# A two-layer graph attention kernel: triangle product, weight sums and loads issued in another order

## The chip, the cores and the metric

The kernel runs on one core of a Trainium2 chip. The metric is the device time of one execution in microseconds (us). The core has TensorE (PE in the profile, with its weight loads as PEld), VectorE (DVE), ScalarE (ACT), GpSimd (POOL) and SyncE (SP), which here only issues DMAs. Each engine runs its own list of instructions in order, and waits on semaphores for the others.

## The reference

The input x is 128 graphs of 64 rows and 768 columns, adj is 128 x 64 x 64 of zeros and ones.

```python
h = jnp.maximum(_layernorm(x, axis=-1), 0.0)
for l in range(2):
    m_left  = jnp.einsum('bsh,oh->bso', h, W_left[l])
    m_right = jnp.einsum('bsh,oh->bso', h, W_right[l])
    u_left  = jnp.einsum('bih,bjh->bij', h, m_left) / temper
    u_right = jnp.einsum('bih,bjh->bij', h, m_right) / temper
    u = u_left * adj_tri + u_left * diag_mask + u_right * jnp.swapaxes(adj_tri, 1, 2)
    delta_exp_u = jnp.exp(u) * adj
    attention = delta_exp_u / (jnp.sum(delta_exp_u, axis=2, keepdims=True) + 1e-10)
    h_lin = jnp.einsum('bsh,oh->bso', h, W_lin[l]) + b_lin[l]
    ctx = jnp.matmul(attention, h_lin)
    h = jax.nn.relu(_layer_norm(ctx, ln_a[l], ln_b[l]))
return x + h    # the x of the input, once
```

adj_tri is the part of adj above the diagonal. So the scores come from one matrix on one side of the diagonal and from the other on the other side, and the product with a constant triangle picks them.

## The kernel before

**Units.** The 8192 rows are cut into 16 groups of 512 rows (8 graphs). A unit is one group in one layer, so there are 32: units 0 to 15 are layer 0, units 16 to 31 layer 1. In a unit PE computes M (768 columns for each side, in three jobs of 256 columns, called jobs 0 to 2), the values V = h W_lin (two jobs, 3 and 4), the scores from h and M after each job (`scores`), and the context of the unit before (`context`, four tiles, put between the products of M). While PE does so, ACT, DVE and POOL prepare the rows of the next unit in two pairs of tiles.

**Two halves of 16 bits.** Each operand is split in a high part in f16 (ACT, `hi`, `h_hi`, `m_high`, `v_high`) and the rest in f16 (DVE `lo`, `m_low`, `v_low`; POOL `h_lo`), and each product is three matmuls. A product of two halves of a matrix is done with seven products in place of eight. For this the weights and h need sums and differences of their blocks: `h_sum` on POOL for h, `own_weight_sums` on DVE or `weight_sums` on POOL for the weights, four instructions for a chunk.

**Plain units.** Units 0 and 16 are the first of their layer. There the sums of the weights do not exist yet, so these units use eight products of plain blocks (`m_block`, `v_block`), and the weights are split while the unit runs. On ACT these units have their own lists, `first_unit` and `second_unit`, and so on DVE. A layer has nine chunks of weights: 0 to 8 in layer 0 (0 to 5 for M, two to a job, 6 to 8 for V) and 9 to 17 in layer 1. A chunk is loaded by SP (`load_chunk`, two DMAs of 384 KB), its blocks are split (steps 0, 1 and B12), its sums are made in place, and these are split (steps 2 and 3, `weight_hi(c, 1)` and `weight_lo(c, 1)`). `W_ORDER` is the order of these splits, the same on both engines; a wait for a split is a wait for its place in it. Each chunk has a slot of memory, and `load_chunk` waits until the chunk that had the slot is fully split: chunks 11, 13 and 15 follow each other in one slot (`res`), and 10, 12, 14 and 16 in another (a part of `hop`).

**h on its way.** Rows are loaded to xr by `load_rows`, normalized (DVE `x_stats`, POOL `x_pow`, DVE `x_shift`, ACT `relu`; layer 1 needs only the relu), split into eight pieces (A11, A12, A21, A22 of the rows and S1 to S4 of their sums), and each piece is transposed by a DMA from `ring`, which has three places, to `hop`. `load_rows` of the second pair waits for the pieces of the first. In unit 1 SP holds the transposes of pieces S2 and S1 until chunks 7 and 8 are fully split, since these pieces land where the chunks lie.

**The triangle.** `tri_mask` (POOL) multiplies the mask of the unit, which `load_adj` brings, by a constant triangle. `masked` on DVE uses it after the last scores. `c_stats`, `c_center`, `c_affine` (DVE, with `c_pow` on POOL) normalize the context of the unit before; `next_context(n, i)` on PE waits for `c_center` of tile i - 1.

The order of the work is written out by hand in these lists; nothing else decides it.

## Time and profile before

| | us |
|---|---|
| median of 3 runs | 2377.1 |
| the runs | 2376.76 to 2383.31 |
| the profiled execution | 2380.22 |
| its span in the trace | 2378.5 |

| engine | busy us | share of the span |
|---|---|---|
| PE | 2291.2 | 96% |
| DVE | 1780.3 | 75% |
| POOL | 936.8 | 39% |
| ACT | 921.0 | 39% |

The profiled execution is 1.7 us longer than its span and 3.1 us longer than the median. The ends of matmuls are modelled, so that a busy PE is not a PE at its peak; but a row in which PE is idle says what ended the idle time. In a row of the timeline the first number is the start in us from the start of the span, the second the duration.

### The profile page before, as it was taken

Reading aid. Unit: us, or ns where it says so; the run is one execution under the profiler, and the core shown is the slowest. Engines: PE = TensorE matmul, PEld = TensorE weight load, DVE = VectorE, ACT = ScalarE, POOL = GpSimd, SP = SyncE. Lnnn points to the kernel's source line nnn. Section 1 sums busy time; section 2 is a strip of 40 time slices with the busy share of each in tenths; the row PEclk is TensorE's granted clock in tenths of the full one; section 3 lists DMA queues with packets and bytes.
Section 4 is the critical chain, followed back from the end, with each engine's and each line's share of the span. In section 5 each row is a group of like instructions: output and inputs, shape, how many; then the busy total and the mean of one; then the engine's idle time right before and its main releaser. Section 6 shows DMA issues by size and latency. Waiting matters only on the chain.

```text
span 2378.5 us, 53532 instructions
## 1 busy us (share of the span) xinstructions
PE 2291.2 (96%) x21712; PEld 1817.9 (76%) x21712; DVE 1780.3 (75%) x3320; ACT 921.0 (39%) x1721; POOL 936.8 (39%) x988
## 2 busy tenths in 40 slices
PE   4989999999999999999998999999999999999996
PEld 3777777887777787777775788877778877778874
DVE  6877777777777778776778777777777777777776
ACT  4433343433443433433434343334333343343321
POOL 1434334434434543443363443443343343344320
PEclk9999999999999999999999999999999999999998
DMA  6324444344334444344433555544455544544431
GB/s 209 84 74 90 93 93 107 92 102 102 84 89 109 91 104 101 80 95 123 112 107 115 120 119 131 119 117 104 125 116 127 128 104 113 125 120 114 127 81 60
DMA packets 458391, 255.96 MB, mean 108 GB/s; under 512 B 403616, under 2 KB 407712, under 8 KB 458144
## 3 DMA queue, kind: packets, MB, share of 16 engines
q1 hardware_dynamic: 458144, 252.54, 43.8%
q8 instruction: 171, 2.80, 0.5%
q14 instruction: 76, 0.62, 0.1%
HBM read 104.60 MB, written 50.33 MB: 65 GB/s over the span
## 4 chain that ended last, share of the span: by engine, by line
PE 78%; DVE 11%; issue 4%; ACT 2%; POOL 2%; DMA 2%; SPq 1%; DVEq 0%; ACTq 0%; POOLq 0%
PE ps_a L1699 9%; PE ps_a L1697 9%; PE ps_a L1701 9%; PE ps_b L1697 5%; PE ps_b L1699 5%; PE ps_b L1701 5%; PE ps_a L1711 4%; PE ps_a L1715 4%; PE ps_a L1713 4%; PE ps_d L1699 2%; PE ps_d L1697 2%; PE ps_d L1701 2%; PE ps_b L1711 2%; PE ps_b L1713 2%; PE ps_b L1715 2%
## 5 line engine op out<-in xcount | busy, mean ns | idle before, releaser
L619 POOL TENSOR_TENSOR ring<-xr,ring 128x384 f16<-128x384 f32 x488 | 487.7, 1013 | 700.6 <-ACT ring L779 700.6
L1697 PE MATMUL ps_a<-hop,w_hi 128*128 128x256 f16 x2160 | 588.8, 273 | 5.0 <-ACT stage L795 2.5
L1699 PE MATMUL ps_a<-hop,w_hi 128*128 128x256 f16 x2160 | 588.8, 273 | 0.0
L1701 PE MATMUL ps_a<-hop,w_lo 128*128 128x256 f16 x2160 | 588.8, 273 | 0.0
L827 ACT ACTIVATE m_hi<-stage 128x512 f16<-128x512 f32 x270 | 169.3, 627 | 377.5 <-DVE stage L1172 220.8
L1184 DVE TENSOR_TENSOR m_lo<-stage,m_hi 128x512 f16<-128x512 f32 x270 | 210.7, 780 | 130.6 <-ACT m_hi L827 130.5
L1697 PE MATMUL ps_b<-hop,w_hi 128*128 128x256 f16 x1080 | 295.2, 273 | 4.9 <-DVE stage L1166 4.9
L1699 PE MATMUL ps_b<-hop,w_hi 128*128 128x256 f16 x1080 | 295.3, 273 | 0.0
L1701 PE MATMUL ps_b<-hop,w_lo 128*128 128x256 f16 x1080 | 295.3, 273 | 0.0
L779 ACT ACTIVATE ring<-xr 128x384 f16<-128x384 f32 x488 | 246.6, 512 | 67.0 <-DMA hop<-ring 56.2
L1697 PEld LDWEIGHTS ps_a<-hop,w_hi 128*128 128x128 f16 x2160 | 211.3, 98 | 41.1 <-ACT stage L795 3.4
L1711 PE MATMUL ps_a<-wv_hi,hop 128*128 128x384 f16 x720 | 236.2, 328 | 5.4 <-DVE stage L1202 5.4
L1699 PEld LDWEIGHTS ps_a<-hop,w_hi 128*128 128x128 f16 x2160 | 211.3, 98 | 34.8
L1713 PE MATMUL ps_a<-wv_lo,hop 128*128 128x384 f16 x720 | 235.6, 327 | 0.0
L1715 PE MATMUL ps_a<-wv_hi,hop 128*128 128x384 f16 x720 | 235.5, 327 | 0.0
L1701 PEld LDWEIGHTS ps_a<-hop,w_lo 128*128 128x128 f16 x2160 | 211.4, 98 | 24.4
L647 POOL TENSOR_TENSOR mask<-mask,tri 128x512 f32<-128x512 f32 x32 | 40.7, 1272 | 420.6 <-DMA mask<-adj_rows 420.6
L1910 PE MATMUL ps_s<-hop,m_hi 128*128 128x64 f16 x1536 | 148.4, 195 | 23.3 <-DVE m_lo L1178 20.0
L1910 PEld LDWEIGHTS ps_s<-hop,m_hi 128*128 128x128 f16 x1536 | 138.1, 99 | 30.9 <-DVE m_lo L1178 21.1
L1265 DVE TENSOR_TENSOR v_lo<-stage,v_hi 128x384 f16<-128x384 f32 x192 | 143.7, 753 | 18.2 <-ACT v_hi L846 15.0
L1308 DVE BATCH_NORM_STATS2 c_bn<-ps_c 128x6 f32<-128x384 f32 x252 | 128.6, 551 | 38.2 <-PE ps_c L1929 37.1
L1352 DVE SCALAR_TENSOR_TENSOR z<-z,c_scale,b_bc 128x768 f32<-128x768 f32 x126 | 140.0, 1111 | 14.4 <-DVE c_scale L1349 0.5
(350 smaller groups left out, 5456.4 us busy)
## 6 DMA issues: line engine op xcount, KB each, us to landing
h_rows<-z SPq DMA_DIRECT2D x64, 384.0 KB, 3.0
xr<-h_rows SPq DMA_DIRECT2D x64, 384.0 KB, 4.0
xr<-x_rows SPq DMA_DIRECT2D x62, 384.0 KB, 3.8
res<-x_rows SPq DMA_DIRECT2D x62, 384.0 KB, 4.1
out<-z SPq DMA_DIRECT2D x62, 384.0 KB, 3.0
mask<-adj_rows SPq DMA_DIRECT2D x32, 256.0 KB, 2.7
hop<-ring SPq DMA_TRANSPOSE x488, 2.8
hop<-w_chunks SPq DMA_DIRECT2D x20, 384.0 KB, 6.7
```

The lines of the kernel that those rows point to most:

```text
L619: nc.gpsimd.tensor_tensor(to[:, 1, :], piece_at(pair_rows(r), i), to[:, 0, :], ALU.subtract).then_inc(s_lo, 1)
L779: nc.scalar.activation(piece_ring(r, i)[:, 0, :], piece_at(pair_rows(r), i), ACT.Copy).then_inc(s_hi, 1)
L827: nc.scalar.activation(m_at(m_hi, c), m_part(stage[:, slot_of(c), :]), ACT.Copy).then_inc(s_m_hi, 1)
L1184: nc.vector.tensor_tensor(m_at(m_lo, c), m_part(stage[:, slot_of(c), :]), m_at(m_hi, c), ALU.subtract).then_inc(s_m_lo, 1)
L1265: nc.vector.tensor_tensor(v_lo[:, tile, cols], src, v_hi[:, tile, cols], ALU.subtract).then_inc(s_v_lo, 1)
L1697: nc.tensor.matmul(to, w_hi[:, w, k, at], h[:, k, :], start=(fresh and oo == 0 and k == 0), stop=False, skip_group_check=True)
L1699: nc.tensor.matmul(to, w_hi[:, w, k, at], h[:, HK + k, :], start=False, stop=False, skip_group_check=True)
L1701: ins = nc.tensor.matmul(to, w_lo[:, w, k, at], h[:, k, :], start=False, stop=(k == HK - 1), skip_group_check=True)
L1711: nc.tensor.matmul(to, h[:, k, at], wv_hi[:, w, k, :], start=(fresh and k == 0), stop=False, skip_group_check=True)
L1713: nc.tensor.matmul(to, h[:, k, at], wv_lo[:, w, k, :], start=False, stop=False, skip_group_check=True)
L1715: ins = nc.tensor.matmul(to, h[:, HK + k, at], wv_hi[:, w, k, :], start=False, stop=(k == HK - 1), skip_group_check=True)
L1910: nc.tensor.matmul(to, hi, h[:, o % HK, at], start=(o == 0 and blk == 0 and q == 0), stop=False, skip_group_check=True)
```

## The change

No instruction is added or taken away, and the order of PE does not change. The following six places change.

1. At the start SP issues the second tiles of x and z ahead of the first weights.
2. In units 0 and 16, `tri_mask` on POOL goes from the head of the unit behind the pieces of the first pair of h.
3. In unit 1, the sums and splits of chunk 8 go from the middle of the unit to its head on DVE and ACT, and `c_stats` and `c_center` of tile 0 go ahead of `x_stats`.
4. In unit 16 the chunk order of splits is changed: sums 11 ahead of blocks 12, blocks 13 ahead of sums 12, sums 13 ahead of blocks 14, and chunk 15 ahead of 17 (V).
5. In unit 16 POOL makes the sums of chunk 13 ahead of the sums of h, and those of 14 ahead of the last two pieces.
6. In unit 16 SP issues load 13 ahead of the first transposes, load 15 behind the transposes of S2 and S3, and load 16 right behind 17.

```diff
-        V_BLOCKS = [(c, step) for c in (17, 15, 16) for step in (0, 1)]
+        V_BLOCKS = [(c, step) for c in (15, 17, 16) for step in (0, 1)]
...
-        W_ORDER += (blocks_of((12,)) + sums_of((11,)) + sums_of((12,)) + blocks_of((13,)) + blocks_of((14,))
-                    + sums_of((13,)) + sums_of((14,)) + V_BLOCKS + V_B12 + sums_of((17,)) + sums_of((15,))
+        W_ORDER += (sums_of((11,)) + blocks_of((12,)) + blocks_of((13,)) + sums_of((12,)) + sums_of((13,))
+                    + blocks_of((14,)) + sums_of((14,)) + V_BLOCKS + V_B12 + sums_of((17,)) + sums_of((15,))
                     + sums_of((16,)))
...
                 sp.dma_start(z[:, t, :], x[(2 * t + 1) * P:(2 * t + 2) * P, :]).then_inc(s_x_first[t], 16)
+            for t in range(2):
                 for c in range(2):
                     load_half(c, t)
...
-                tri_mask(n)
                 if begins:
                     weight_sums(11)
+                if not is_plain(n):
+                    tri_mask(n)
...
                     h_lo(r, A22)
+                if begins:
+                    weight_sums(13)
...
+                if not begins and sums:
                     h_lo(r, S1)
                 if begins:
-                    weight_sums(13)
+                    weight_sums(14)
                 if before:
                     c_pow(n - 1, 3)
+                if begins:
+                    h_lo(r, S1)
                 if sums:
                     h_lo(r, S4)
-                if begins:
-                    weight_sums(14)
+                if is_plain(n):
+                    tri_mask(n)
...
                 u2(n, par, 0)
                 u4(n, par, 0)
+                if is_unit(n, 1):
+                    weight_hi(8, 1)
...
                 if open_v:
                     v_low(n - 1, 1, 21)
+                if is_unit(n, 1):
+                    c_stats(n - 1, 0)
+                    c_center(n - 1, 0)
+                    own_weight_sums(8)
                 if stats:
                     x_stats(r, 0)
                     x_stats(r, 1)
-                if before:
+                if before and not is_unit(n, 1):
                     c_stats(n - 1, 0)
                     c_center(n - 1, 0)
+                if is_unit(n, 1):
+                    weight_lo(8, 1)
...
                 exchange(18)
-                if is_unit(n, 1):
-                    own_weight_sums(8)
-                    weight_lo(8, 1)
```

The lists `second_unit` of ACT and DVE follow the new `W_ORDER` in the same way; their calls are moved and none is added.

**POOL, from the end of its setup through the first pair of unit 0, before.** x_scale is `x_pow`, ring is `h_lo`, xr is `h_sum`, mask is `tri_mask`.

```order
L719 MEMSET block_ones 64x64
L647 TENSOR_TENSOR mask<-mask,tri 128x512
L613 TENSOR_TENSOR x_scale<-x_var,neg_half_pow 128x1 x2
L619 TENSOR_TENSOR ring<-xr,ring 128x384 x4
L625 TENSOR_TENSOR xr<-xr 128x384
L628 TENSOR_TENSOR xr<-xr 128x384
L632 TENSOR_TENSOR xr<-xr 128x384
L636 TENSOR_TENSOR xr<-xr 128x384
L619 TENSOR_TENSOR ring<-xr,ring 128x384 x4
```

The same stretch in the changed kernel:

```order
L726 MEMSET block_ones 64x64
L614 TENSOR_TENSOR x_scale<-x_var,neg_half_pow 128x1 x2
L620 TENSOR_TENSOR ring<-xr,ring 128x384 x4
L626 TENSOR_TENSOR xr<-xr 128x384
L629 TENSOR_TENSOR xr<-xr 128x384
L633 TENSOR_TENSOR xr<-xr 128x384
L637 TENSOR_TENSOR xr<-xr 128x384
L620 TENSOR_TENSOR ring<-xr,ring 128x384 x4
L648 TENSOR_TENSOR mask<-mask,tri 128x512
```

The product with the triangle went from in front of the two x_scale to the end.

**DVE in unit 1, from the first m_lo, before.** x_bn and x_mv are `x_stats`, c_bn, c_mv and z `c_stats` and `c_center` (z with c_mv), stage from ps_b is `c22` of job 0.

```order
L1184 TENSOR_TENSOR m_lo<-stage,m_hi 128x8x64
L1143 BN_STATS x_bn<-xr 128x6 x2
...
L1148 TENSOR_SCALAR x_var<-x_mv 128x1
L1308 BN_STATS c_bn<-ps_c 128x6 x2
...
L1311 BN_AGGR c_mv<-c_bn 128x2
L1339 SCALAR_TENSOR_TENSOR z<-ps_c,c_mv,a_bc 128x768
L1154 SCALAR_TENSOR_TENSOR x_bias<-x_mv,x_scale 128x1 x2
L1166 SCALAR_TENSOR_TENSOR stage<-ps_b,stage 128x512
```

The same stretch in the changed kernel; hop0 to hop0 are the sums of chunk 8, wv_lo are their splits:

```order
L1193 TENSOR_TENSOR m_lo<-stage,m_hi 128x8x64
L1317 BN_STATS c_bn<-ps_c 128x6 x2
...
L1348 SCALAR_TENSOR_TENSOR z<-ps_c,c_mv,a_bc 128x768
L1126 TENSOR_TENSOR hop0<-hop0 128x384
L1128 TENSOR_TENSOR hop0<-hop0 128x384
L1131 TENSOR_TENSOR hop0<-hop0 128x384
L1133 TENSOR_TENSOR hop0<-hop0 128x384
L1152 BN_STATS x_bn<-xr 128x6 x2
...
L1108 SCALAR_TENSOR_TENSOR wv_lo<-hop0,wv_hi 128x6x128 x2
L1163 SCALAR_TENSOR_TENSOR x_bias<-x_mv,x_scale 128x1 x2
L1175 SCALAR_TENSOR_TENSOR stage<-ps_b,stage 128x512
```

c_center came forward past the two x_stats, and six instructions of chunk 8 came in ahead of stage from ps_b.

**SP in unit 16, from the bias to the second pair's transposes, before.** res<-w_chunks are loads 13 and then 15, hop0<-w_chunks 14 and then 16, v_hi 17.

```order
L505 DMA blin_bc<-b_lin 128x768
L445 DMA_TRANSPOSE hop1<-ring 128x6x128 x4
L481 DMA h1_rows<-z 128x768 x2
L419 DMA res<-w_chunks 128x768 x2
L419 DMA hop0<-w_chunks 128x768 x2
...
L445 DMA_TRANSPOSE hop1<-ring 128x6x128 x2
L433 DMA xr<-h1_rows 128x768 x2
L419 DMA v_hi<-w_chunks 128x768 x2
...
L547 DMA b_bc<-ln_b 128x768
L419 DMA res<-w_chunks 128x768 x2
L419 DMA hop0<-w_chunks 128x768 x2
L445 DMA_TRANSPOSE hop1<-ring 128x6x128 x8
```

The same stretch in the changed kernel:

```order
L505 DMA blin_bc<-b_lin 128x768
L419 DMA res<-w_chunks 128x768 x2
L445 DMA_TRANSPOSE hop1<-ring 128x6x128 x4
L481 DMA h1_rows<-z 128x768 x2
L419 DMA hop0<-w_chunks 128x768 x2
L445 DMA_TRANSPOSE hop1<-ring 128x6x128 x2
L419 DMA res<-w_chunks 128x768 x2
...
L433 DMA xr<-h1_rows 128x768 x2
L419 DMA v_hi<-w_chunks 128x768 x2
L419 DMA hop0<-w_chunks 128x768 x2
...
L445 DMA_TRANSPOSE hop1<-ring 128x6x128 x8
```

Load 13 went ahead of the first four transposes, load 15 ahead of the last two of the first pair, and load 16 next to load 17.

## Rows read from the trace of the kernel before

**Rows 1.** The page's first part: busy us, share of the span, instructions.

```profile
PE 2291.2 (96%) x21712; PEld 1817.9 (76%) x21712; DVE 1780.3 (75%) x3320; ACT 921.0 (39%) x1721; POOL 936.8 (39%) x988
```

**Rows 2.** PE's waits over the span: us in total, times, longest.

```profile
PE ps_s L1910 <- DVE m_lo L1178: 20.0, 4, 13.6
...
PE ps_d L1761 <- DVE wv_lo L1099: 7.0, 1, 7.0
...
PE ps_b L1697 <- DVE stage L1166: 4.9, 1, 4.9
```

**Rows 3.** Timeline of PE in unit 0: start, us, instruction, [idle before, releaser].

```profile
57.63 0.23 PE L1910 MATMUL ps_s<-hop,m_hi 128*128 128x64 f16 x1 [13.62 <-DVE m_lo L1178]
...
81.02 0.23 PE L1910 MATMUL ps_s<-hop,m_hi 128*128 128x64 f16 x1 [3.87 <-DVE m_lo L1178]
```

**Rows 4.** Timeline of PE in unit 1.

```profile
134.18 0.34 PE L1927 MATMUL ps_c<-v_hi,att_hi 128*128 128x384 f16 x1 [1.21 <-DVE z L1339]
...
164.84 0.28 PE L1697 MATMUL ps_a<-hop,w_hi 128*128 128x256 f16 x1 [1.18 <-ACT stage L795]
...
176.73 0.39 PE L1697 MATMUL ps_b<-hop,w_hi 128*128 128x256 f16 x1 [4.86 <-DVE stage L1166]
```

**Rows 5.** Timeline of PE in unit 16.

```profile
1222.27 0.20 PE L1910 MATMUL ps_s<-hop,m_hi 128*128 128x64 f16 x1 [2.26 <-DVE m_lo L1178]
...
1260.01 0.48 PE L1761 MATMUL ps_d<-wv_hi,hop 128*128 128x384 f16 x1 [7.00 <-DVE wv_lo L1099]
```

**Rows 6.** Timeline of SP at the start.

```profile
1.72 0.90 SPq L419 DMA_DIRECT2D hop<-w_chunks  x2
2.66 0.43 SPq L567 DMA_DIRECT2D xr<-x_rows  x1
```

**Rows 7.** Timeline of DVE at the start.

```profile
9.40 1.02 DVE L1143 BATCH_NORM_STATS2 x_bn<-xr 128x6 f32<-128x384 f32 x2 [2.27 <-DMA xr<-x_rows]
```

**Rows 8.** The chain that ended last, 29 to 50 us: start, us, what.

```profile
30.62 10.22 DMA mask<-adj_rows
40.98 1.26 POOL mask L647
```

**Rows 9.** Timeline of DVE in unit 0.

```profile
42.79 0.16 DVE L1154 SCALAR_TENSOR_TENSOR x_bias<-x_mv,x_scale 128x1 f32<-128x1 f32 x1 [11.83 <-POOL x_scale L613]
...
80.27 0.68 DVE L1178 SCALAR_TENSOR_TENSOR m_lo<-ps_d,m_hi 128x512 f16<-128x512 f32 x1
```

**Rows 10.** Timeline of DVE in unit 1.

```profile
138.71 1.02 DVE L1339 SCALAR_TENSOR_TENSOR z<-ps_c,c_mv,a_bc 128x768 f32<-128x768 f32 x1
...
160.36 0.55 DVE L1117 TENSOR_TENSOR hop<-hop 128x384 f32<-128x384 f32 x1
...
163.60 1.82 DVE L1099 SCALAR_TENSOR_TENSOR wv_lo<-hop,wv_hi 128x768 f16<-128x768 f32 x2 [0.91 <-ACT wv_hi L747]
171.92 1.02 DVE L1143 BATCH_NORM_STATS2 x_bn<-xr 128x6 f32<-128x384 f32 x2 [6.50 <-DMA xr<-x_rows]
```

**Rows 11.** Timeline of SP in unit 1.

```profile
165.52 2.54 SPq L445 DMA_TRANSPOSE hop<-ring  x2
```

**Rows 12.** Windows: length, busy us by engine, PEclk, DMA share, GB/s.

```profile
176.70:180.50 3.80, 3.77 (x18) 2.70 (x19) 2.29 (x4) 3.04 (x6) 1.98 (x3) 0.50 0.02 4
```

**Rows 13.** Timeline of PE in unit 1, the third context product (tile index 2).

```profile
141.06 0.33 PE L1927 MATMUL ps_c<-v_hi,att_hi 128*128 128x384 f16 x1
```

**Rows 14.** Timeline of DVE in unit 0, the sums of chunk 6.

```profile
95.96 1.23 DVE L1117 TENSOR_TENSOR z<-z 128x384 f32<-128x384 f32 x1
```

**Rows 15.** Timeline of POOL at the head of unit 16.

```profile
1201.88 1.42 POOL L647 TENSOR_TENSOR mask<-mask,tri 128x512 f32<-128x512 f32 x1 [26.31 <-DMA mask<-adj_rows]
```

**Rows 16.** Timeline of SP in unit 16.

```profile
1244.61 0.85 SPq L419 DMA_DIRECT2D v_hi<-w_chunks  x2
...
1250.95 0.80 SPq L419 DMA_DIRECT2D hop<-w_chunks  x2
```

**Rows 17.** Timeline of ACT in unit 16.

```profile
1258.03 1.46 ACT L747 ACTIVATE wv_hi<-hop 128x768 f16<-128x768 f32 x2 [0.42 <-DMA hop<-w_chunks]
```

More of the change, by code:

```diff
@@ L505, in unit @@
                     sp.dma_start(blin_bc[:], b_lin[1:2, :].broadcast_to([P, H])).then_inc(s_blin, 16)
+                    load_chunk(13)
                 if before == 1:
@@ L532, in unit @@
                     transpose(n, r, S3)
+                if begins:
+                    load_chunk(15)
                 if has_before(n):
@@ L541, in unit @@
                     load_chunk(17)
+                    load_chunk(16)
                 if has_before(n):
@@ L680, in unit @@
                     h_lo(r, S3)
+                if not begins and sums:
                     h_lo(r, S1)
                 if begins:
[L683 removed]
+                    weight_sums(14)
                 if before:
                     c_pow(n - 1, 3)
+                if begins:
+                    h_lo(r, S1)
                 if sums:
                     h_lo(r, S4)
[L688 to L689 removed]
+                if is_plain(n):
+                    tri_mask(n)
                 if ends:
@@ L921, in second_unit @@
                 v_high(n - 1, 1, 22)
+                weight_hi(11, 1)
                 v_high(n - 1, 1, 12)
@@ L933, in second_unit @@
                 h_hi(r, A21)
-                weight_hi(12, 1)
+                blocks_hi(13)
                 m_high(n, par, 0, 21)
                 h_hi(r, A22)
+                weight_hi(12, 1)
                 m_high(n, par, 1, 11)
+                m_high(n, par, 1, 22)
+                weight_hi(13, 1)
                 h_hi(r, S2)
-                m_high(n, par, 1, 22)
-                blocks_hi(13)
+                blocks_hi(14)
+                m_high(n, par, 1, 12)
                 h_hi(r, S3)
-                m_high(n, par, 1, 12)
-                blocks_hi(14)
+                m_high(n, par, 1, 21)
+                weight_hi(14, 1)
                 h_hi(r, S1)
-                m_high(n, par, 1, 21)
+                hi(15, 0)
+                hi(15, 1)
+                m_high(n, par, 2, 11)
                 h_hi(r, S4)
-                weight_hi(13, 1)
-                m_high(n, par, 2, 11)
-                weight_hi(14, 1)
-                for c, step in V_BLOCKS:
+                for c, step in V_BLOCKS[2:]:
                     hi(c, step)
@@ L1447, in second_unit @@
                 v_low(n - 1, 1, 21)
-                blocks_lo(12)
+                weight_lo(11, 1)
                 c_stats(n - 1, 0)
@@ L1451, in second_unit @@
                 m_low(n, par, 0, 22)
+                blocks_lo(12)
                 c_affine(n - 1, 0)
-                weight_lo(11, 1)
                 c_stats(n - 1, 1)
@@ L1456, in second_unit @@
                 m_low(n, par, 0, 12)
+                blocks_lo(13)
+                m_low(n, par, 0, 21)
                 c_affine(n - 1, 1)
                 weight_lo(12, 1)
-                m_low(n, par, 0, 21)
                 c_stats(n - 1, 2)
@@ L1464, in second_unit @@
                 m_low(n, par, 1, 22)
-                blocks_lo(13)
+                weight_lo(13, 1)
+                blocks_lo(14)
                 m_low(n, par, 1, 12)
-                blocks_lo(14)
                 c_stats(n - 1, 3)
                 c_center(n - 1, 3)
+                m_low(n, par, 1, 21)
                 c_affine(n - 1, 3)
-                m_low(n, par, 1, 21)
-                weight_lo(13, 1)
+                weight_lo(14, 1)
+                lo(15, 0)
+                lo(15, 1)
                 m_low(n, par, 2, 11)
-                weight_lo(14, 1)
-                for c, step in V_BLOCKS:
+                for c, step in V_BLOCKS[2:]:
                     lo(c, step)
```

7 lines of the change are left out of this document (removed).

## The prediction

> **What bounds the kernel now.** I read the busy table first. PE is busy 2291.2 us of a span of 2378.5, 96%, and DVE 75% [rows 1]. The order of PE does not change, so at most its idle time is at stake, about 87 us by subtraction, and time that it spends at a low clock. The second view is the list of PE's waits. The reader is to see that the time stands in few places: the scores wait 20.0 us for m_lo in four waits, one V product waits 7.0, one M product 4.9 [rows 2]. The third view, the timeline of PE, says where. Unit 0 has 13.62 us ahead of its first scores and 3.87 ahead of its second [rows 3]. Unit 1 has 1.21, 1.18 and 4.86 [rows 4], unit 16 has 2.26 and 7.00 [rows 5]. Nearly every place that the diff touches stands in front of one of these, so the work is to ask of each what comes last there, and what comes last once that is gone. Measurement can tell a difference of about 0.3%, 7 us, from none.
>
> **Start.** SP issues the first weights ahead of the second tile of x, and each such issue of two takes 0.90 us [rows 6]. DVE then stands 2.27 us until the tile is there at 9.40 [rows 7]. In the changed kernel the second tiles of x and z are queued ahead of all four weight pieces. The tile then waits for nothing ahead of it in the queue, so the wait can go whole, and no more than whole: 0 to 2.3. The weight pieces land about where the tile landed before, and they are needed at about 10.4, when DVE has done with the tile (9.40 + 1.02), so I take a little off: **1.9**.
>
> **Unit 0.** The chain shows the mask's load, 10.22 us from its issue at 30.62, and then the product with the triangle on POOL at 40.98 [rows 8]. x_scale is behind this product in POOL's list, and DVE waits 11.83 us for x_scale until 42.79 [rows 9]; it was free at 42.79 − 11.83 = 30.96. POOL needs about half a microsecond for x_scale, and its input is long there. With the product behind the pieces of h this wait is gone. What is late next is DVE itself: from 42.79 to the m_lo at 80.27 [rows 9] its list has next to no gap, since PE waits for it at 57.63 and again at 81.02. So the list moves as one piece by 11.8 us. PE would have been ready for the first scores at 57.63 − 13.62 = 44.01, m_lo now ends at about 57.6 − 11.8 = 45.8, and a wait of 1.8 stays there, and the 3.87 stays too. **11.8**, and that is also about the upper end (with 3.87 as well it would be 15.7). The lower end is 2: the input of something else on DVE in this stretch may come late, for the first transposes of h are now issued some 12 us earlier, into the queue that carries the chunk loads, and the mask shows that a transfer there can take 10.22 us [rows 8]. These pieces have some 10 us until PE wants them, so I put no cost on it. The product with the triangle itself takes 1.26 and is used behind the last scores, 40 us later than it was made. It costs nothing; were that cover gone, it would be 1.3.
>
> The Trainium skill ("DMA: Bandwidth & Descriptors", the section on queues, rings and completion order) says that within one queue of one DMA engine descriptors start in order. By that the transposes stand behind the loads issued before them, and the trace agrees so far as the small mask took 10.22 us [rows 8]. It leaves the sum as it is, since the need for them comes later, and is what the smallest of the rivals rests on.
>
> **Unit 1.** Today x_stats stands ahead of c22 of job 2 on DVE, and waits 6.50 us for rows that are loaded late [rows 10]. They are late because SP holds the transposes until chunk 8 is fully split, and so issues them at 165.52 [rows 11], right behind the splits at 163.60 + 1.82. PE waits 4.86 for it at 176.73 [rows 4]. The 18 products behind it took 3.80 at a granted clock of 0.50 [rows 12], half speed, so 1.9 of it is lost to the clock. The next 1.18 at 164.84 is ACT, busy with the splits of chunk 8. With chunk 8 split some 25 us earlier SP issues the transposes as soon as the pieces are made, and all of that goes: 4.86 + 1.9 + 1.18 = 7.9. c_center ahead of x_stats takes off the 1.21 at 134.18 too (it stood behind two x_stats of 1.0 and more), 0.6 more for products right behind the long wait: 9.8 in all, the upper end.
>
> Against this DVE gets, ahead of c22 of job 0, four sums and two splits. A sum takes 0.55 at its shortest [rows 10], four with their starts 2.35, and the splits 1.82: together 4.2. Queued behind them are c22, m_lo and c_center of tile 1, which ended at 138.71 + 1.02 = 139.7 [rows 10] and now ends at 143.9. The third context product needs it, began at 141.06 [rows 13], and could begin at 139.9 with the 1.21 gone. So a new wait of about 4.0 arises, and some 1.6 at a low clock behind it. 9.8 − 5.6 is 4.2; I take **4**. The ends: a sum took 1.23 where POOL worked on h beside it [rows 14]; four of those are 4.9, or 2.6 more, and the gain is 1.4. If besides the rows of x are late from another reason, the 7.9 do not come and the new wait does: −5. The other end is 9.8.
>
> The Trainium skill ("SBUF — State Buffer", who interferes with whom) says that DVE with two inputs in SBUF and GpSimd share a pair of ports by an exclusive lock. The sum at 1.23 against 0.55 is of that kind. By the rule the unit would be worth 1.4 if POOL were busy all through the sums, and 4 if not; POOL has little to do just then, since it waits for the relu.
>
> **Unit 16.** On POOL the product with the triangle waits 26.31 us for its mask until 1201.88 [rows 15], and the sums of chunk 11 behind it. In the changed kernel these are done before, some 8 us of work pulled out of the jam. Chunk 12's sums and splits, the loads 13, 15 and 16 that wait for a slot, and m_lo in between all come earlier. The 2.26 at 1222.27 [rows 5] stands behind such splits on DVE, and goes. The 7.00 at 1260.01 [rows 5] is chunk 16: its load is issued at 1250.95 [rows 16], its data are there at 1258.03 [rows 17], 7.1 us later. Now it is issued directly behind load 17, which went at 1244.61 [rows 16] and takes 0.85, so at 1245.5 to 1247, and lands at 1253 to 1254.5. Load 17's bytes are in flight before it, so up to a microsecond more. V's product may then start at about 1255.5 where it was 1260.01: 4.5. But behind it stands m_lo of job 2, for which PE now comes earlier too, and the 7.00 was also time in which DVE caught up. I value the two waits at 4.5 + 2.26 less about half, since it is the same DVE list, with sums 14 and two more splits ahead of them: **3.5**, with 0 and 8 as ends.
>
> **Sum.** 1.9 + 11.8 + 4 + 3.5 = 21.2. The profiled execution took 2380.2, so 2359.0. It is 3.1 above the median of 2377.1, so the median becomes **2356**. Rest of the units: nothing changes in their lists.
>
> **Rivals.**
> First, units 1 and 16 net nothing: what they gain at one wait is lost at another of the same chain. For it speaks that DVE in both is full around the place, and that c_center of tile 1 gets 4.2 us of new work ahead of it. Against it, that the 4.86 and the 7.00 come from SP's order, not DVE's work. Then only start and unit 0 count, 13.7: 2363.
> Second, the waits of all four stretches vanish nearly whole (1.9 + 15.7 + 6 + 6.5, about 30): 2347. For it speaks that waits that follow each other in a chain vanish together, against it the density of DVE's list in unit 0.
> Third, no change: the wait in unit 0 comes back behind another input. The transposes of the first pieces would have to land 10 us late, or x_scale be held by another thing. Then only about half of the 7.5 of units 1 and 16 stays, 2373.
> Fourth, slower, by one mechanism: unit 16's circle of slots. Load 15 waits on SP until the sums of chunk 13 are split. These sums stand now ahead of the sums of h on POOL, and if they and DVE's work hold each other up (1.23 for 0.55 [rows 14]), the sums of h come late, the transposes of the last pieces with them, the rows' load behind those, and loads 17 and 16 behind that. Every microsecond goes then to V's product. It decides from 28 us of delay on (21.2 and 7), which gives 2384. The row of load 17 at 1244.61, 6 us ahead of load 16, shows that there is slack, so this is unlikely.
>
> **How the numbers follow.** The forecast has 0.60, the first rival 0.22, the second 0.10, the third 0.05, the fourth 0.03. The range 2348 to 2367 holds the forecast with its bounds (unit 1 at −5 gives 2365, all at the upper ends 2345) and the first rival whole, and touches the second; it leaves out the third and fourth and half of the second, with some of the tails, under 2 in 10. Faster by more than 0.3% means under 2370: the forecast and the first two rivals, 0.92. The third is no change, 0.05, the fourth slower, 0.03.
>
> **What would show it.** In the profile of the changed kernel: the second x tile reaches DVE at about 7.3 in place of 9.40. DVE's x_bias of unit 0 comes at about 29 with no wait for POOL. The first scores start at about 43.9, the second at 67.3. In unit 1 there is no 4.86, and PE waits some 3 to 4 at the third context product. In unit 16 the wait ahead of the V product is under 6 and load 16 goes right behind load 17. The busy sums of the engines stay. I am wrong if DVE still waits for anything about 10 us in unit 0, if the rows of unit 1's second pair are late still, or if load 16 is issued after 1250.

## The result and the profile after

| kernel | median us | runs |
|---|---|---|
| before | 2377.1 | 2376.76 to 2383.31 |
| changed | 2360.1 | 2356.50 to 2362.09 |

The ratio is 0.9923 with a 95% interval of 0.9909 to 0.9936, so the change takes off between 15 and 22 us, 17.0 by the medians. The forecast was 2356, a gain of 21. Later, beside other kernels, the changed kernel came out at 2356.5 where the kernel before had 2377.2, a ratio of 0.9916 (0.9898 to 0.9934) and 20.7 us. Of all executions in this document three ran far longer than the others of their kernel (2993, 7763 and 8187 us), and no median here counts them.

The profiled execution took 2356.5, with a span of 2354.8. The page's first part, against [rows 1]:

```profile
PE 2284.6 (97%) x21712; PEld 1814.7 (77%) x21712; DVE 1778.1 (76%) x3320; ACT 921.7 (39%) x1721; POOL 939.0 (40%) x988
```

The counts are the same on each engine, and the busy times move by 7 us at most (PE's, which has less time at a low clock). PE's waits over the span (what waits, for what, us in total, times, longest), against [rows 2]:

```profile
PE ps_s L1924 <- DVE m_lo L1187: 7.6, 2, 5.5
PE ps_d L1775 <- DVE wv_lo L1108: 6.2, 1, 6.2
...
PE ps_c L1941 <- DVE z L1348: 3.6, 2, 2.7
...
PE ps_a L1757 <- DVE w_lo L1108: 3.1, 1, 3.1
...
PE ps_b L1711 <- DVE stage L1175: 1.0, 1, 1.0
```

The waits of the scores for m_lo fell from 20.0 us to 7.6, and the single wait for `stage` from 4.9 to 1.0. The V product's wait for chunk 16 fell from 7.0 to 6.2 only. One wait is new: a context product of unit 1 waits 2.7 for z (c_center). One grew: a product of job 2 in unit 16 waits 3.1 for the splits of chunk 14, where the same product of the kernel before waited 1.0:

```profile
1235.31 0.28 PE L1743 MATMUL ps_a<-hop,w_hi 128*128 128x256 f16 x1 [1.02 <-DVE w_lo L1099]
```

Timeline of PE in the changed kernel, in units 0, 1 and 16 (start, us, instruction, [idle before, releaser]), against [rows 3 to 5]:

```profile
43.85 0.20 PE L1924 MATMUL ps_s<-hop,m_hi 128*128 128x64 f16 x1 [2.02 <-DVE m_lo L1187]
...
68.29 0.24 PE L1924 MATMUL ps_s<-hop,m_hi 128*128 128x64 f16 x1 [5.54 <-DVE m_lo L1187]
...
126.14 0.28 PE L1711 MATMUL ps_b<-hop,w_hi 128*128 128x256 f16 x1 [1.02 <-DVE stage L1175]
...
131.02 0.34 PE L1941 MATMUL ps_c<-v_hi,att_hi 128*128 128x384 f16 x1 [2.73 <-DVE z L1348]
...
1211.68 0.40 PE L1757 MATMUL ps_a<-hop,w_hi 128*128 128x256 f16 x1 [3.09 <-DVE w_lo L1108]
...
1236.79 0.48 PE L1775 MATMUL ps_d<-wv_hi,hop 128*128 128x384 f16 x1 [6.22 <-DVE wv_lo L1108]
```

The first scores went from 57.63 to 43.85 and the second from 81.02 to 68.29. In unit 1 nothing of 4.86 is left.

**Where the time went.** PE's order is the same in all kernels here, so the first context product of a unit is a mark that can be compared. The table gives its time in unit 1, and the length of two stretches between such marks, from the timeline of each kernel's profiled execution. The last column is the part of the second stretch that is unit 16's own.

| kernel | unit 1's mark at | unit 1's to unit 3's | unit 15's to unit 17's | unit 16's to unit 17's |
|---|---|---|---|---|
| before | 126.98 | 152.73 | 172.48 | 97.77 |
| changed | 114.23 | 145.87 | 169.91 | 96.79 |
| changed, again | 114.70 | 146.02 | 171.29 | 96.56 |

Up to unit 1's mark 12.75 was gained, in the first stretch 6.86, in the second 2.57. The twelve units between, whose lists are the same, gave 1.04 (846.35 became 845.31), and the rest of the span about 0.5.

Of the 2.57 only 1.0 lies in unit 16. The other 1.6 lies in unit 15 and is TensorE's clock, not the change. Both executions of the changed kernel wait 2.67 us for the scores of unit 15, and then run the same products, in the first of the two at full clock and in the second at half of it (windows of the first and then of the second: stretch, its length, busy us of the engines, PEclk, DMA share, GB/s):

```profile
1155.00:1157.00 2.00, 2.00 (x36) 1.48 (x33) 0.69 (x1) 0.34 (x1) 0.00 (x0) 1.00 1.05 73
...
1155.00:1157.00 2.00, 2.00 (x29) 1.59 (x27) 0.55 (x1) 0.00 (x0) 0.00 (x0) 0.50 0.74 75
```

The two spans differ by 23.7 us where the medians differ by 17.0, because the profiled execution was 3.1 us longer than the median of its kernel before the change, and 3.6 shorter (2356.5 against 2360.1) after it.

### The profile page after: what moved, and what is told of

Read it like the earlier page. It is cut to its first block, busy times and chain, and to the rows that moved or that the text cites. A ratio compares the mean times of both kernels' runs of the same rounds, so it can differ in the third digit from the quotient of the medians.

```text
span 2354.8 us, 53532 instructions
## 1 busy us (share of the span) xinstructions
PE 2284.6 (97%) x21712; PEld 1814.7 (77%) x21712; DVE 1778.1 (76%) x3320; ACT 921.7 (39%) x1721; POOL 939.0 (40%) x988
## 4 chain that ended last, share of the span: by engine, by line
PE 82%; DVE 11%; issue 3%; ACT 2%; POOL 1%; DMA 1%; SPq 0%; DVEq 0%; ACTq 0%; POOLq 0%
PE ps_a L1715 9%; PE ps_a L1713 9%; PE ps_a L1711 9%; PE ps_b L1715 5%; PE ps_b L1713 5%; PE ps_b L1711 5%; PE ps_a L1725 5%; PE ps_a L1729 4%; PE ps_a L1727 4%; PE ps_d L1715 2%; PE ps_d L1713 2%; PE ps_d L1711 2%; PE ps_b L1727 2%; PE ps_b L1729 2%; PE ps_b L1725 2%
```

## The experiments

All kernels below were run beside the kernel before on the same chip. The kernel before had medians of 2373.8, 2377.2, 2378.0 and 2373.0 in the four groups of runs, so each difference is taken inside its group.

### Each part alone

Four kernels are the kernel before with one part of the change. The start:

```diff
                 sp.dma_start(z[:, t, :], x[(2 * t + 1) * P:(2 * t + 2) * P, :]).then_inc(s_x_first[t], 16)
+            for t in range(2):
                 for c in range(2):
                     load_half(c, t)
```

> The kernel before, and in it only the start: x and z tiles ahead of the first weights. Theory (parts add): DVE gets the second tile 2.3 us earlier, but then still stands for x_scale behind the product with the triangle, whose mask is loaded from an issue only about 1.7 us earlier; so the first scores come about 1.7 us earlier than 57.63 and the time is 1.5 to 2 us shorter. Rival (hidden by the mask): the mask lands when the same bytes ahead of it have landed, at the old 40.84, and the gain up to the first scores is under 0.5 us.

The triangle in unit 0:

```diff
-                tri_mask(n)
+                if not is_unit(n, 0):
+                    tri_mask(n)
...
+                if is_unit(n, 0):
+                    tri_mask(n)
```

> The kernel before, and in it only the product with the triangle of unit 0 behind the pieces of h. Theory: the wait of 11.83 us on DVE goes, the first scores come at 57.63 - 11.8 = 45.8, about 1.1 us is lost again up to the second scores since POOL's product now runs beside the splits of DVE; total 10.7 us shorter, 2366.4. Rival (start and triangle only work together): under 10 us up to the first scores.

Unit 1, on DVE (and `weight_hi(8, 1)` on ACT behind `u4(n, par, 0)`):

```diff
+                if is_unit(n, 1):
+                    c_stats(n - 1, 0)
+                    c_center(n - 1, 0)
+                    own_weight_sums(8)
                 if stats:
                     x_stats(r, 0)
                     x_stats(r, 1)
...
+                if is_unit(n, 1):
+                    weight_lo(8, 1)
```

> The kernel before, and in it only unit 1's change. Theory: the wait of 4.86 us goes with its low clock, waits of about 1.0 and 2.7 arise at c22 of job 0 and at the third context product; between the first row of unit 1 and unit 2 some 6.9 us are gained, as in the trace of the changed kernel, so 2370.2. Rival (my sum of the prediction): 4 us, 2373. Second rival: the gain of the changed kernel there comes from being in another phase after unit 0, and alone it is under 3.

Unit 16, items 4 to 6 of the change with its own product with the triangle:

```diff
+                if begins:
+                    load_chunk(15)
...
                     load_chunk(17)
+                    load_chunk(16)
...
+                if begins:
+                    weight_sums(13)
```

> The kernel before, and in it only unit 16's change (splits, sums, loads, and its product with the triangle). Theory: 2.6 us as in the trace of the changed kernel, 2374.5, with waits of about 3 us ahead of a product of job 2 and of about 6 ahead of V. Rival (mine of the prediction): 3.5, and the 3 us wait absent. Rival: none, since what the order of splits gains, the later pieces of h on ACT and POOL give back ahead of loads 17 and 16.

What was measured, with the kernel before of this group at 2373.8:

| kernel | median us | gain | ratio, 95% interval | unit 1's mark | 1 to 3 | 15 to 17 | 16 to 17 |
|---|---|---|---|---|---|---|---|
| start alone | 2371.0 | 2.8 | 0.9980 to 0.9999 | 125.07 | 152.21 | 173.13 | 98.39 |
| triangle alone | 2363.2 | 10.6 | 0.9938 to 0.9970 | 116.10 | 151.85 | 173.51 | 98.82 |
| unit 1 alone | 2367.6 | 6.2 | 0.9967 to 0.9987 | 126.24 | 146.08 | 173.23 | 98.57 |
| unit 16 alone | 2371.5 | 2.3 | 0.9985 to 1.0005 | 125.86 | 152.11 | 172.10 | 97.38 |

The gains add up to 22, and together they were 17.0 in the first measurement and 20.7 in the second; for the second I had expected 21, the sum of the parts, with 17 as the rival. So the parts do not depend on each other by anything that these runs can tell. The marks show the size of each better than the totals, and also how well they repeat: three kernels with the old start and the old place of the triangle (before, unit 1 alone, unit 16 alone) have unit 1's mark at 126.98, 126.24 and 125.86.

*The start.* The mask's load is issued earlier with everything else, and lands earlier. Timeline of POOL, start alone, the product with the triangle, against 40.98 in [rows 8]:

```profile
39.09 1.27 POOL L648 TENSOR_TENSOR mask<-mask,tri 128x512 f32<-128x512 f32 x1 [24.90 <-DMA mask<-adj_rows]
```

Its load went at 28.74 where it went at 30.62 before, the product began 1.9 us earlier, and so did the first scores (55.74 in place of 57.63). The rival, in which the bytes ahead of it fix the landing, is out. Against the three marks above the start gave 0.8 to 1.9 us; inside the changed kernel (114.23 and 114.70 against 116.10 of the triangle alone) 1.4 to 1.9.

*The triangle.* PE's timeline, triangle alone:

```profile
45.69 0.20 PE L1913 MATMUL ps_s<-hop,m_hi 128*128 128x64 f16 x1 [1.69 <-DVE m_lo L1181]
...
70.11 0.23 PE L1913 MATMUL ps_s<-hop,m_hi 128*128 128x64 f16 x1 [7.12 <-DVE m_lo L1181]
```

11.9 us are gained up to the first scores, and 10.9 up to the second. What took 1.0 back is in DVE's and POOL's timelines of the same kernel. DVE, the splits of V's blocks:

```profile
62.40 2.80 DVE L1102 SCALAR_TENSOR_TENSOR wv_lo<-hop,wv_hi 128x384 f16<-128x384 f32 x2
```

POOL beside it:

```profile
60.32 2.93 POOL L619 TENSOR_TENSOR ring<-xr,ring 128x384 f16<-128x384 f32 x2 [3.12 <-ACT ring L782]
63.22 1.57 POOL L647 TENSOR_TENSOR mask<-mask,tri 128x512 f32<-128x512 f32 x1
```

The two splits took 2.80, and in the kernel before 1.01 (75.09 in its timeline of DVE), where POOL had nothing to do beside them.

*Unit 1.* Its stretch is 146.08, as in the changed kernel (145.87 and 146.02), against 151.85 to 152.21 of the others of its group: 5.8 to 6.1 us, and 6.2 by the total. It does not need the other parts.

*Unit 16.* Its stretch is 172.10 against 173.13 to 173.51 of the others of its group: 1.0 to 1.4 us, and about 2 by the total, which does not stand clear of zero. PE still waits 7.00 us ahead of the V product (6 was expected), and 3.52 for the splits of chunk 14.

### The triangle later still

```diff
                     x_pow(r + 1, 1)
+                if is_unit(n, 0):
+                    tri_mask(n)
```

> The changed kernel with unit 0's product with the triangle still later on POOL, behind x_scale of the second pair. Theory: DVE's last splits of V ahead of the second scores (2.80 for two where 1.01 stood before) lose about 1.0 to 1.3 us to that product; without it the second scores come at 67.1 to 67.3 in place of 68.29. Rival: the pieces of h on POOL alone make them slow, and the second scores stay at 68.3. The time is 1 us shorter or the same, which the total can hardly tell.

The changed kernel of the same group had the second scores at 68.72. PE's timeline here:

```profile
67.44 0.23 PE L1926 MATMUL ps_s<-hop,m_hi 128*128 128x64 f16 x1 [4.43 <-DVE m_lo L1189]
...
82.77 0.34 PE L1777 MATMUL ps_a<-res,hop 128*128 128x384 f16 x1 [0.63 <-DVE m_lo L1189]
```

The second scores come 0.9 to 1.3 us earlier, and the two splits that took 2.80 take 1.73 (at 60.80 in DVE's timeline), so about 1.1 of the stretch was the product with the triangle, the rest the pieces of h. But the V product that waits for m_lo is at 82.77, where the changed kernel has it at 82.66 and 83.11, and unit 1's mark is at 114.43 between 114.23 and 114.70. The microsecond is lost again a few us behind the second scores, and in the same way. POOL's product at its new place, and DVE beside it:

```profile
70.96 1.33 POOL L648 TENSOR_TENSOR mask<-mask,tri 128x512 f32<-128x512 f32 x1
...
71.20 1.50 DVE L1133 TENSOR_TENSOR v_lo<-v_lo 128x384 f32<-128x384 f32 x1
```

The sum on DVE takes 1.50, where its three neighbours take 0.55 or 0.56, and the changed kernel has 0.56 for it too. That is 0.9 us. The total (2357.2 against 2356.5) says the same.

### Unit 1: the sums of chunk 8 elsewhere

```diff
                 m_low(n, par, 0, 21)
+                if is_unit(n, 1):
+                    own_weight_sums(8)
+                    weight_lo(8, 1)
```

> The changed kernel with the sums and splits of chunk 8 in unit 1 behind m_lo 21 of job 0 instead of ahead of x_stats (on ACT behind m_hi 21). Theory: the waits of 1.02 and 2.73 at c22 of job 0 and at the third context product go, and no 4.86 comes back, since chunk 8 is still split some 4 us ahead of the transposes that wait for it; 3.5 us faster than the changed kernel between unit 1 and 2. Rival: DVE is the bound of the whole stretch, the wait comes back at the first scores or at the fourth context product, and the gain is under 1 us.

It came out at 2359.0, and the stretch of unit 1 at 149.17 in place of 146.02: 3.2 us lost. The waits of 1.0 and 2.7 are gone, and a new one stands on PE:

```profile
139.32 0.40 PE L1711 MATMUL ps_a<-hop,w_hi 128*128 128x256 f16 x1 [4.92 <-ACT stage L802]
```

It waits for a copy on ACT (`u2`) that stood behind the splits of chunk 8, and ACT waited there for the sums on DVE. These now met the sums of h on POOL. DVE, the first two:

```profile
132.69 1.35 DVE L1126 TENSOR_TENSOR hop<-hop 128x384 f32<-128x384 f32 x1
134.08 1.24 DVE L1128 TENSOR_TENSOR hop<-hop 128x384 f32<-128x384 f32 x1
```

1.35 and 1.24 where the changed kernel has 0.55 and 0.56 for the same instructions. Neither the theory nor the rival named this wait; it is the price of [rows 14] at another place. The place that the change chose, while POOL waits for `x_stats` on DVE, is the cheap one.

Then the sums went to POOL, behind its product with the triangle, where it idles 10.09 us ahead of x_scale, in a kernel that also had one edit in unit 0 and one in unit 16:

```diff
                 if not is_plain(n):
                     tri_mask(n)
+                if is_unit(n, 1):
+                    weight_sums(8)
...
-                own_weight_sums(4)
                 m_low(n, par, 1, 21)
+                own_weight_sums(4)
...
+                    c_pow(n - 1, 2)
                 if sums:
                     for i in (S1, S3, S2, S4):
                         h_sum(r, i)
```

> The changed kernel with one edit in each of three stages, which lie far enough apart that each is read from its own stretch. Unit 0: DVE's sums of chunk 4 behind m_lo 21 of job 1 in place of ahead of it. Theory: the second scores come 2.4 us earlier; rival: DVE's list is as long as before up to the next wait of PE, so all of it is back by unit 1. Unit 1: the sums of chunk 8 on POOL behind its product with the triangle, where it idles about 10 us, and no longer on DVE. Theory: 2.35 us less ahead of c22 of job 0 and c_center of tile 1, so that the wait of 2.73 and the 1.03 become about 1.4 together, 2.3 us gained; rival: POOL and DVE hold each other up and nothing is gained. Unit 16: only c_pow of tile 2 ahead of the sums of h. Theory: it gives 2 to 3 of the 8.3 us that it gave with the pieces together, at the wait for the splits of chunk 14; rival: nothing, the time is lost again at V, whose wait for load 16 does not depend on it.

2355.7 against 2378.0, a ratio of 0.9915 (0.9899 to 0.9932), the same as the changed kernel. By stages: in unit 0 the second scores came at 65.60, 2.7 us earlier than 68.29, and the V product behind them at 82.22, 0.4 earlier, with a wait of 1.79 for m_lo. The rival was right, DVE's list is as long as before. In unit 16 `c_pow` was expected to give 2 to 3 us, and unit 16's own stretch went from 96.56 and 96.79 to 95.66, so it gave about 1: the wait for the splits of chunk 14 fell to 1.84, and the wait ahead of the V product grew to 7.97. There too most of it was lost again, as the rival had it. In unit 1 the waits of 1.0 and 2.7 went, and this stood in their place on PE, and on DVE in the kernel that follows, which has the same edit:

```profile
116.69 0.32 PE L1944 MATMUL ps_c<-v_hi,att_hi 128*128 128x384 f16 x1 [3.03 <-issue]
```

"issue" stands for an unnamed releaser here; the context product needs att_hi and att_lo. Timeline of DVE in the kernel with all edits together (below):

```profile
112.60 2.04 DVE L1313 CAST att_hi<-e_t 64x256 f16<-64x256 f32 x2
114.67 2.31 DVE L1317 TENSOR_TENSOR att_lo<-e_t,att_hi 64x256 f16<-64x256 f32 x2
```

POOL beside it, the sums of chunk 8:

```profile
112.21 1.21 POOL L602 TENSOR_TENSOR hop<-hop 128x384 f32<-128x384 f32 x1
113.50 0.99 POOL L604 TENSOR_TENSOR hop<-hop 128x384 f32<-128x384 f32 x1
114.57 0.99 POOL L607 TENSOR_TENSOR hop<-hop 128x384 f32<-128x384 f32 x1
```

In the changed kernel the two pairs on DVE take 0.61 and 0.87. They take 2.04 and 2.31 beside POOL, 2.9 us more, and the context product waits 3.0. So unit 1's mark comes 2.0 us later (116.69 against 114.70) and the stretch behind it is 2.0 shorter (143.98 against 146.02): nothing is gained. The Trainium skill ("SBUF — State Buffer", who interferes with whom) says that DVE and GpSimd share a pair of ports that one of them holds for a whole instruction: with DVE when it has two inputs in SBUF, or copies or casts in a mode with two ports. The trace agrees: POOL's four sums end at 113.42, 114.50, 115.56 and 116.70, and the two casts and the two subtractions on DVE end 0.14 to 0.28 us behind them, at 113.57, 114.64, 115.84 and 116.98, while an instruction of DVE that reads PSUM keeps its time beside POOL (c_center in unit 1 of the changed kernel, 1.02 at 137.85, with POOL's sums of h from 136.88 to 138.96).

### Unit 16: what holds load 16

The V product still waits 6.22 us. SP's timeline of the changed kernel, against [rows 16]:

```profile
1220.62 5.41 SPq L445 DMA_TRANSPOSE hop<-ring  x2
1226.22 0.92 SPq L433 DMA_DIRECT2D xr<-h_rows  x2
...
1227.24 1.51 SPq L419 DMA_DIRECT2D v_hi<-w_chunks  x2
1228.80 0.91 SPq L419 DMA_DIRECT2D hop<-w_chunks  x2
```

Load 17 went at 1227.24. With the 20.65 us that the changed kernel is ahead at unit 15's mark this is 1247.9 in the time of the kernel before, where it went at 1244.61: load 17 is 3.3 us later, and load 16 at 1249.5 is only 1.5 earlier than 1250.95. Counted from unit 16's mark, where the changed kernel is 22.24 us ahead since its clock in unit 15 was full, load 16 goes at 1251.0 and is no earlier at all. What holds both is the rows' load, which waits for the transposes of S1 and S4 at 1220.62 (two in 5.41 us). S4 is late on ACT. ACT's timeline, the last m_hi and S4:

```profile
1222.74 0.60 ACT L820 ACTIVATE m_hi<-ps_a 128x512 f16<-128x512 f32 x1 [2.70 <-PE ps_s L1928]
1223.24 0.52 ACT L786 ACTIVATE ring<-xr 128x384 f16<-128x384 f32 x1
```

The change put S4 behind the m_hi of job 2, and this one waits 2.70 us for PE's scores. S1 is late as well (1218.38), since the change put it behind the splits of chunk 14, and ACT waits 7.67 us there for POOL's sums:

```profile
1216.90 1.58 ACT L754 ACTIVATE w_hi<-hop 128x768 f16<-128x768 f32 x2 [7.67 <-POOL hop L609]
```

So both pieces were put ahead of all that:

```diff
                 m_high(n, par, 1, 21)
-                weight_hi(14, 1)
                 h_hi(r, S1)
+                h_hi(r, S4)
+                weight_hi(14, 1)
```

(POOL's `h_lo` of both ahead of `weight_sums(14)` in the same way), first together with `c_pow` of tile 2 ahead of the sums of h:

> The changed kernel with two things in unit 16: the pieces S1 and S4 are split on ACT and POOL ahead of the sums of chunk 14 in place of behind (S4 stood behind an m_hi that waits for PE), and c_pow of tile 2 stands ahead of the sums of h. Theory: load 17 and 16 are issued late only because the rows' load ahead of them waits for S4; with S4 early load 16 goes at about 1222 to 1224 in place of 1228.8, and of the 6.22 at the V product 4 to 6 us go; c_pow takes 2.5 us off DVE ahead of the splits of chunk 14, and the 3.09 becomes about 0.6. Together 6 to 8 us faster than the changed kernel. Rival: load 16 waits for the splits of chunk 14 (its slot), or the loads' landing gets slower, and the gain is under 3 us.

2347.3 against 2377.2, ratio 0.9875 (0.9859 to 0.9891): 9.2 us faster than the changed kernel of the same group (2356.5), and 29.8 than the kernel before. The stretch of unit 16 took 162.98 in place of 171.29, which is 8.3. Then the pieces alone (the figures of this expectation go by the stretch from unit 15's mark):

> The changed kernel with only the pieces S1 and S4 in unit 16 ahead of the sums of chunk 14, c_pow left where it is. Theory: the two edits of unit 16 gave 8.3 us together and c_pow alone 2.5, so the pieces alone give 5 to 6: load 16 goes 5 us or more earlier and the wait at the V product is gone, while the wait of some 3 us for the splits of chunk 14 stays. Rival: only both together do it, the pieces alone give under 3, since the splits of chunk 14, whose slot load 16 takes, are then late.

2346.1 against 2373.0, ratio 0.9892 (0.9875 to 0.9908). The stretch took 161.62, 9.7 less than in the changed kernel, measured again. But 1.6 of this is the clock in unit 15 once more (73.10 from unit 15's mark to unit 16's, where that execution of the changed kernel and the one with both edits have 74.73). Unit 16's own stretch went from 96.56 to 88.52, so the pieces alone gave 8.0, and with `c_pow` it took 88.25. The expectation missed: the pieces alone give all of it, not 5 to 6. It had subtracted 2.5 for `c_pow` alone (168.77 against 171.29), and 1.6 of that was the same step in unit 15; `c_pow` gives about 1 without the pieces and nothing that can be told beside them. By the totals it is 26.9 us faster than the kernel before, where the changed kernel had 20.7 and 17.0, so 6 to 10 us more. SP's timeline of this kernel:

```profile
1216.68 0.92 SPq L433 DMA_DIRECT2D xr<-h_rows  x2
1217.70 1.79 SPq L419 DMA_DIRECT2D v_hi<-w_chunks  x2
...
1222.29 0.81 SPq L419 DMA_DIRECT2D hop<-w_chunks  x2
```

S1 and S4 leave ACT at 1208.14 and 1209.99. The rows' load goes 9.5 us earlier than at 1226.22 and load 16 6.5 us earlier than at 1228.80, and PE does not wait ahead of the V product at all. Which of the two orders on ACT held more, S1 behind the splits of chunk 14 or S4 behind the m_hi, was not tried apart. The one wait left is for the splits of chunk 14, on PE:

```profile
1212.79 0.39 PE L1756 MATMUL ps_a<-hop,w_hi 128*128 128x256 f16 x1 [5.22 <-DVE w_lo L1107]
```

It grew from 3.09 to 5.22, since those splits on DVE met the pieces on POOL (2.66 and 2.13 where 1.93 and 1.41 stood), and still the stretch is shorter, as the wait of 6.22 behind it and its low clock went.

### All together, and the best

```diff
+        POOL_SUMS = [5, 8] + list(range(WCH, WCH + 6))
...
+                if is_unit(n, 0):
+                    weight_sums(5)
```

> The changed kernel with unit 16's two edits (the pieces S1 and S4 ahead of the sums of chunk 14, c_pow of tile 2 ahead of the sums of h), the sums of chunks 5 and 8 on POOL in place of DVE, DVE's sums of chunk 4 behind m_lo 21 of job 1, unit 0's product with the triangle behind the second pair's x_scale, and DVE's splits of chunk 8 behind m_lo 21 of job 0 in unit 1. Theory: unit 0 gains 2 to 3 us (DVE has 2.35 less up to the V products), unit 1 gains 3.7 (both waits gone), unit 16 8.3: 14 us faster than the changed kernel, some 34 than the kernel before. Rival: POOL's sums in unit 0 and DVE's work beside them stretch each other, as the sums of 1.24 did beside POOL, and unit 0 gains nothing; in unit 1 the time comes back at the next DVE wait; only unit 16's 8.3 stay, 29 us faster than the kernel before.

2350.6 against 2378.0, ratio 0.9888 (0.9874 to 0.9903). The rival was nearer: unit 1's mark at 117.08 and unit 3's at 260.47 (the changed kernel: 114.70 and 260.72), so that units 0 and 1 gave 0.3 us together where I expected 6. Unit 16 kept its gain (88.81 for its own stretch, 161.92 from unit 15's mark).

The last kernel has unit 16's two edits, and the sums of chunk 8 on POOL ahead of the wait for the mask:

```diff
+                if is_unit(n, 1):
+                    weight_sums(8)
                 if not is_plain(n):
                     tri_mask(n)
```

> The changed kernel with unit 16's two edits, and in unit 1 the sums of chunk 8 on POOL ahead of its product with the triangle (where POOL stood 11 us for the mask) and their splits on DVE behind m_lo 21 of job 0. Theory: behind the mask they met att_hi and att_lo on DVE and made these 2.04 and 2.31 us long in place of 0.61 and 0.87; ahead of the mask they meet the end of unit 0's V work on DVE, which mostly reads one operand from PSUM, so that the waits of 1.0 and 2.7 in unit 1 go and no 3.0 comes: 3 to 4 us faster than the kernel with unit 16's edits alone (2347.3), 2343.5. Rival: DVE's sums of chunk 7 and its v_lo beside POOL get longer, the context products wait for att_lo, and nothing is gained.

2345.6 against 2373.0, ratio 0.9887 (0.9872 to 0.9901), beside 2346.1 of the pieces alone: the same. Unit 1's stretch fell to 142.28, 3.7 less than 146.02 as the theory said, but its mark moved to 117.42, 2.7 later than 114.70, as the rival said, with v_lo beside POOL at 1.35 and 1.29 in place of 0.55; what is left of both at unit 3's mark is 1.0 (259.70 against 260.72). So the kernel to keep is the changed one with the two pieces moved, with or without `c_pow` (0.9875 and 0.9892, whose intervals overlap): 27 to 30 us faster than the kernel before.

## Why the prediction was right, and where it was not

The time 2360.1, and 2356.5 when measured again, lies in the range of 2348 to 2367, and the gain of 17.0 and 20.7 is near the 21 forecast. Unit 0 carries it, by the mechanism that was named; three terms had a step wrong, and that these misses cancel in the sum is luck.

1. *Start, 1.9.* The second tile reached DVE at 7.11 (7.3 was said, in place of 9.40), so the 2.27 went whole. 0.8 to 1.9 of it arrived at unit 1's mark. PE's own first product hardly moved, from 16.18 to 15.98, and two small waits for transposes behind it (0.61 and 0.94) went instead.
2. *Unit 0, 11.8.* x_bias came at 29.01 with no wait for POOL ("about 29"), and the first scores at 43.85 ("about 43.9") with 2.02 of wait left ("1.8"). The second were forecast for 67.3 and came at 68.29, with 5.54 of wait in front of them where I had left 3.87. The step that failed is that moving the product with the triangle costs nothing: the cover that I named was its late use, and I did not ask what DVE did beside it at the new place. (The cover itself was longer than I said: the product is used at 106.46 in the kernel before, 65 us later and not 40.) It cost 1.0 at the second scores, and 10.6 was measured for the part alone. The transposes that are issued earlier cost nothing, as said.
3. *Unit 1, 4.* 6.2 by the total of the part alone, 5.8 to 6.9 by the stretch. The 7.9 of the late rows went, and c_center(1) made the context product wait 2.73, with 1.03 ahead of it, 3.8 where 4.0 was said. The term that failed is the 1.6 at a low clock behind the new wait. The windows of the changed kernel:

```profile
43.80:47.80 4.00, 3.95 (x57) 3.50 (x58) 4.00 (x4) 2.84 (x6) 2.51 (x2) 0.57 0.05 11
...
131.00:134.00 3.00, 2.98 (x25) 2.39 (x26) 2.85 (x6) 1.10 (x2) 1.75 (x3) 1.00 0.79 153
...
1211.60:1215.60 4.00, 3.92 (x22) 2.93 (x23) 3.84 (x10) 0.00 (x0) 2.80 (x3) 0.58 0.95 267
1236.80:1242.60 5.80, 5.75 (x18) 2.44 (x18) 5.65 (x10) 5.16 (x10) 2.08 (x2) 0.53 0.12 45
```

Behind the wait of 2.73 the granted clock stayed at 1.00; behind those of 2.02, 3.09 and 6.22 it was 0.57, 0.58 and 0.53. Without the 1.6 the sum would have been 5.8. But the term is not simply nothing. Six profiled executions have this wait of 2.73 at this product, since unit 1 is the same in them: the changed kernel twice, unit 1 alone, the triangle later, and the two kernels with the pieces. In four the clock stayed at 1.00, and the next context product came 10.4 us later; in the two with the pieces it fell and this took 11.9, so 1.5 us were lost, as I had priced it. The window behind the wait in the kernel with the pieces alone:

```profile
130.90:134.40 3.50, 3.46 (x15) 2.07 (x16) 3.35 (x6) 1.11 (x2) 2.26 (x3) 0.56 0.79 153
```

So the cost was right in size, and wrong in being counted as certain: whether it comes differs between executions of the same list. The sums of chunk 8 took 0.55 or 0.56 each, POOL being idle (it waited for `x_stats`, and not for the relu), so the lower bound was not needed. It was also added up wrongly: 1.4 less the 7.9 is −6.5 and not −5, which leaves the forecast at 2366.5, still in the range.
4. *Unit 16, 3.5.* 2.3 by the total alone; by unit 16's own stretch 1.0 and 1.2 for the changed kernel against the kernel before, 0.4 to 1.4 for the part alone against its group. The wait of 2.26 went, as said. The step that failed is the issue of loads 17 and 16: I put load 16 at 1245.5 to 1247, and it went at 1249.5 in that time, or 1251.0 counted from unit 16's mark, beyond the 1250 that I had named as the sign of being wrong. I took the rows' load, which stands ahead of both, to stay where it was, and did not follow the pieces that it waits for through ACT's list, where the change puts S1 behind splits that wait for POOL, and S4 behind an m_hi that waits for PE. That the wait of 1.0 for the splits of chunk 14 would grow to 3.1 was not forecast either. The fourth rival had this chain (pieces, rows' load, loads 17 and 16) but with another cause and only on its bad side; that it held 8 us of gain, as moving the two pieces showed, I did not see.
5. *The sum.* The first rival (units 1 and 16 net nothing, 2363) is out: unit 1 alone gave 6.2. By the totals of the parts alone the misses are +0.9 (start), −1.2 (unit 0), +2.2 (unit 1) and −1.2 (unit 16), so the sum fits better than its terms do. The transposes that are issued earlier carried the third rival, and not the smallest one, as the prediction says.

Open stays why the first measurement has 17.0 and the second 20.7; both intervals hold both numbers.

## What to carry to other kernels

When an instruction is moved off the path of one engine, look at what the neighbouring engine does at the new place: here each move of work on POOL or DVE to a place where both read SBUF gave back 1 to 3 us. Look at both ends of the move: the product with the triangle cost DVE a microsecond at each of the two places that were tried behind the pieces. When a load is moved, follow what the instruction queued ahead of it waits for, through every engine's list: two small pieces, a few places too late on ACT and POOL, were worth more than all that was done to the order of the loads. Where a full list on one engine feeds several waits, taking away the first one gains only what the last one allows. And before a microsecond or two between two traces is put down to an edit, see whether the clock behind an old wait was the same in both.

## What the runs showed that I had not expected

- DVE's cast and subtraction for the attention went from 0.61 and 0.87 us to 2.04 and 2.31 beside POOL's sums: up to three times their time, while POOL's own sums took 0.99 to 1.21, where 0.99 to 1.01 is their shortest.
- The length of PE's wait alone does not tell the clock behind it: 1.00 behind 2.73 us, 0.57 behind 2.02 and 0.58 behind 3.09 in one execution, and behind the same wait of 2.73 at the same product 1.00 in four executions and 0.56 or 0.57 in two. What sets it was not tried.
- Stretches that no edit touches differ by steps of about 0.6 us between executions of equal code, and of 1.6 in unit 15, and unit 1's mark differs by 1.1 us, so that a part worth 2 us is read from its stretch, and from more than one execution.
